# FFN of a macaron block: thirteen experts per register load, y's two sums together, weight planes and heads at other steps, attention's maxima unscaled on ScalarE

## The diff under test

The register loads take 13 tiles instead of 4. VectorE adds both halves of y one after the other, before hT_lo. Four heads instead of two are computed inside the first steps; the planes of w2 are spread over other steps, with the low planes of experts 0 to 2 on GpSimd instead of 5 to 7; the heads' planes begin at step 9 instead of 5, the attention scales move from step 4 to step 8, and ScalarE makes its second and third bias plane before its step 0. In attention ScalarE, not VectorE, multiplies the negated maximum by the unscaling factor.

```diff
--- before.py
+++ after.py
@@ -48,7 +48,7 @@
     SHIFT, RSTD, ID = D, D + 1, D + 2
     R = 12
     SX_BITS, H_BITS, W2_BITS = 4, 8, 15
-    BATCH = 4
+    BATCH = 13
     PLANES = (0, P // 2, 3 * P // 4)
 
     x_rows = x.rearrange("b n d -> (b n) d").rearrange("(p t) d -> p t d", t=T)
@@ -285,9 +285,9 @@
         UNITS = NG * HG
         LAG_T, LAG_AV = 3, 8
         XT_BANK, LOGIT_BANK, WT_BANK, WW_BANK = [0, 1], [2, 3], 4, 5
-        M_BANK = [6, 3, 6, 3, 6, 3, 6, 6]
-        VW_BANK = [7, 2, 7, 2, 7, 2, 7, 7]
-        BEFORE_FFN = H - 2
+        M_BANK = [6, 3, 6, 3, 6, 6, 6, 6]
+        VW_BANK = [7, 2, 7, 2, 7, 7, 7, 7]
+        BEFORE_FFN = H - 4
         LOGITS, RANKS0, RANKS, TOTALS = 0, P, 0, 64
         TOTAL_BANK, PLACE_BANK, RANK_BANK = 1, 0, 7
 
@@ -312,7 +312,7 @@
         ROW_STEP, STAT_STEP, LOGIT_STEP, RANK_STEP = 1, 2, 4, 7
 
 
-        SCALES_AT, NORMS = 4, 3 * P
+        SCALES_AT, NORMS = 8, 3 * P
 
 
         LEAST_EXP = 77
@@ -408,15 +408,15 @@
-        SPLIT_STEP = 5
+        SPLIT_STEP, BIAS_AT = 9, 3
 ...
         W1_PLANES = {0: [3], 1: [4], 2: [5], 3: [6], 4: [7]}
-        W2_HIGHS = {1: [2, 3], 2: [4], 3: [5], 4: [6], 5: [7]}
-        W2_LOWS = {2: [0], 3: [1], 4: [2], 5: [3], 6: [4]}
-        POOL_LOWS = range(5, E)
+        W2_HIGHS = {1: [2], 3: [3], 4: [4], 5: [5], 6: [6], 7: [7]}
+        W2_LOWS = {5: [3], 6: [4], 7: [5], 8: [6], 9: [7]}
+        POOL_LOWS = range(0, 3)
 
 
         STATS_AT, MOMENTS_AT, SHIFT_AT, NORM_AT, TURN_AT, KEEP_AT, SCORES_AT = (SLOTS + k
@@ -611,7 +611,7 @@
                     .then_inc(vw_lo, 1)
 
             def w2_low(e):
-                done = 2 * (e - POOL_LOWS[0])
+                done = 2 * e
                 pool.wait_ge(w2_hi, e + 1)
                 apart(pool, pool_passed)
                 pool.tensor_scalar(W2RAW[:, e, :, :], W2RAW[:, e, :, :], W2S, 1.0, ALU.mult, ALU.mult)\
@@ -626,9 +626,8 @@
                 gather(j)
             for j in range(SLOTS):
                 gather(j + LEAD)
-                if j == R - LEAD - 1:
-                    for e in POOL_LOWS:
-                        w2_low(e)
+                if j in POOL_LOWS:
+                    w2_low(j)
                 for h, part in split_at(j + 5, 1):
                     if part == 1:
                         vw_low(h)
@@ -811,6 +810,10 @@
                 if h == 3:
                     b1_square()
                     bias_high(0)
+                if h == BIAS_AT:
+                    bias_high(1)
+                if h == BEFORE_FFN - 1:
+                    bias_high(2)
 
             def ln_norm(job, tiles_):
                 act.wait_ge(ln_shift, job + 1)
@@ -855,10 +858,10 @@
                         w2_high(1)
                     if r == 1 and m == STAT_STEP + 1:
                         x2T_evac(NG - 1)
-                    if r == 0 and m < 2:
+                    if r == 0 and BEFORE_FFN + m < H:
                         head(BEFORE_FFN + m)
-                    if r == 0 and m in (1, 2):
-                        ww_square(m - 1)
+                    if r == 0 and m in (4, 5):
+                        ww_square(m - 4)
                     if r == 0 and m in W2_HIGHS:
                         for e in W2_HIGHS[m]:
                             w2_high(e)
@@ -872,11 +875,8 @@
                     if r == 0 and m > SCORES_AT:
                         slot(m - SCORES_AT - 1)
 
-                if r == 0:
-                    bias_high(1)
                 slot_norm(0)
                 if r == 0:
-                    bias_high(2)
                     w2_high(0)
                 step(0)
                 if r == 1:
@@ -885,6 +885,9 @@
 
             def slot(n):
                 if unit(n):
+                    act.wait_ge(neg_max, n + 1)
+                    act.activation(NMS[:, n % 4:n % 4 + 1], NM[:, n % 4:n % 4 + 1], ACT.Copy, scale=MUN)\
+                        .then_inc(neg_max_ready, 1)
                     act.wait_ge(neg_max_ready, n + 1)
                     if n >= 4:
                         act.wait_ge(pT_ps, n - 3)
@@ -1326,17 +1329,14 @@
                         dve.wait_ge(s_y, SLOTS * r + j + 1)
                         v.scalar_tensor_tensor(out=row, in0=BK[6 + j % 2][:, 0:D], scalar=YUN, in1=row,
                                                op0=ALU.mult, op1=ALU.add).then_inc(s_yhi, 1)
+                        dve.wait_ge(s_yhi, SLOTS * r + j + 1)
+                        v.scalar_tensor_tensor(out=row, in0=BK[6 + j % 2][:, D:2 * D], scalar=YUN, in1=row,
+                                               op0=ALU.mult, op1=ALU.add).then_inc(s_fin, 1)
                     if live(m, 2):
                         j = m - 2
                         dve.wait_ge(s_hhi, SLOTS * r + j + 1)
                         v.scalar_tensor_tensor(out=HTL[:, j % 3, :], in0=h_bank(j)[:, :], scalar=0.0,
                                                in1=HTH[:, j % 3, :], op0=ALU.max, op1=ALU.subtract).then_inc(s_hlo, 1)
-                    if live(m, 5):
-                        j = m - 5
-                        row = XS[:, j % R, 0:D]
-                        dve.wait_ge(s_yhi, SLOTS * r + j + 1)
-                        v.scalar_tensor_tensor(out=row, in0=BK[6 + j % 2][:, D:2 * D], scalar=YUN, in1=row,
-                                               op0=ALU.mult, op1=ALU.add).then_inc(s_fin, 1)
                     if live(m, 0):
                         dve.wait_ge(s_xhi, SLOTS * r + m + 1)
                         v.scalar_tensor_tensor(out=XTL[:, m % 2, :], in0=BK[m % 2][:, 0:P], scalar=2.0 ** SX_BITS,
@@ -1483,9 +1483,6 @@
                     dve.wait_ge(scores, n + 1)
                     v.tensor_reduce(NM[:, n % 4:n % 4 + 1], score_bank(n)[:, :], AX.X, ALU.max, negate=True)\
                         .then_inc(neg_max, 1)
-                    dve.wait_ge(neg_max, n + 1)
-                    v.tensor_scalar(NMS[:, n % 4:n % 4 + 1], NM[:, n % 4:n % 4 + 1], MUN, None, ALU.mult)\
-                        .then_inc(neg_max_ready, 1)
                 if unit(n - LAG_T - 1):
                     u = n - LAG_T - 1
                     dve.wait_ge(pT_hi, u + 1)
@@ -1638,10 +1635,10 @@
                         e = loaded.pop(j)
                         if r == 0 and j == 0:
                             pe.wait_ge(bias_scaled, 2)
-                        if r == 0 and j < E:
-                            pe.wait_ge(w2_lo, min(j + 1, POOL_LOWS[0]))
                         if r == 0 and j in POOL_LOWS:
-                            pe.wait_ge(w2_lo_pool, 2 * (j + 1 - POOL_LOWS[0]))
+                            pe.wait_ge(w2_lo_pool, 2 * (j + 1))
+                        elif r == 0 and j < E:
+                            pe.wait_ge(w2_lo, j + 1 - len(POOL_LOWS))
                         pe.wait_ge(s_hlo, SLOTS * r + j + 1)
                         if j >= 2:
                             pe.wait_ge(s_fin, SLOTS * r + j - 1)
@@ -1678,9 +1675,9 @@
                             last = three(h_, W1H[:, ds(e1, 1), own], W1L[:, ds(e1, 1), own],
                                          XTH[:, j % 2, :].unsqueeze(1), XTL[:, j % 2, :].unsqueeze(1), False, True)
                         last.then_inc(s_h, 1)
-                    if r == 0 and m < 2:
+                    if r == 0 and BEFORE_FFN + m < H:
                         head_rest(BEFORE_FFN + m)
-                    if r == 0 and m == 3:
+                    if r == 0 and m == SCALES_AT - 1:
                         pe.wait_ge(ctxT_squares, WW_SQUARED)
                         pe.matmul(BK[0][:, NORMS:NORMS + 2], ONES[0:C, :], SQW[0:C, :], start=True, stop=True)\
                             .then_inc(ctxT_norms_ps, 1)
```

## The computation

```python
def ffn(x):                                   # x: (16, 256, 128)
    logits = einsum('bsd,ed->bse', x, gate_w) + gate_b + expert_bias
    top = argmax(logits, axis=-1)             # 8 experts, D_FF = 512
    out = 0
    for e in range(8):
        h = relu(einsum('bsd,df->bsf', x, w1[e]) + b1[e])
        out += (top == e)[..., None] * (einsum('bsf,fd->bsd', h, w2[e]) + b2[e])
    return out

def attn(x, context):                         # 8 heads of 128, every row sees all 512 keys
    q, k, v = split(x @ Wq), split(context @ Wk), split(context @ Wv)
    sim = einsum('hid,hjd->hij', q, k) * 128 ** -0.5
    mean = sim.mean(-1, keepdims=True)
    p = softmax((sim - mean) * 1.5 + mean)
    return merge(einsum('hij,hjd->hid', p, v)) @ Wout + bout

x = x + 0.5 * ffn(layernorm(x))
x = x + attn(layernorm(x), context)
x = x + 0.5 * ffn(layernorm(x))
```

## Where the time went without the edit

| | |
|---|---|
| time, median of 3 runs (lowest to highest) | 750.04 us (749.84 to 751.33) |
| profiled execution: its time, its span | 749.31 us, 747.5 us |
| TensorE busy (matmuls), of the span | 680.0 us, 91% |
| VectorE busy | 623.6 us, 83% |
| ScalarE busy | 514.6 us, 69% |
| GpSimd busy | 342.0 us, 46% |
| 70 to 80 us: TensorE busy, VectorE busy, granted clock | 5.42, 9.03 us, 0.66 |
| 300 to 400 us: TensorE, VectorE, ScalarE busy, granted clock | 96.58, 91.13, 75.66 us, 1.00 |

### Its profile

The page is one execution under the profiler, slowest core; times in us unless marked ns, Lnnn a source line. Parts: engine busy times, 40 slices in busy tenths (PEclk is TensorE's granted clock), DMA queues, the critical chain, the costliest instruction groups (busy, mean ns, idle before and its releaser), DMA issues.

```text
span 747.5 us, 16976 instructions
## 1 busy us (share of the span) xinstructions
PE 680.0 (91%) x5175; PEld 454.4 (61%) x5175; DVE 623.6 (83%) x1854; ACT 514.6 (69%) x1151; POOL 342.0 (46%) x437
## 2 busy tenths in 40 slices
PE   8785988889999999999999999999999998998882
PEld 7664877755555655655656655565565555777771
DVE  7688776889899899899899989989989998586662
ACT  4676666667778767867867777876786876555550
POOL 7054566524334346335435544634633543364443
PEclk9898899999999999999999999999999999999997
DMA  9910143220000000000000000000000010032110
GB/s 250 316 34 10 48 97 89 58 63 11 1 1 2 1 1 16 1 0 12 5 1 8 8 1 2 15 2 1 15 2 1 12 48 0 17 95 63 53 47 5
DMA packets 31029, 26.41 MB, mean 35 GB/s; under 512 B 5001, under 2 KB 26159, under 8 KB 30944
## 3 DMA queue, kind: packets, MB, share of 16 engines
q1 hardware_dynamic: 26496, 18.67, 8.8%
q0 software_dynamic: 3520, 6.40, 3.2%
q10 hardware_dynamic: 928, 0.27, 0.2%
HBM read 15.78 MB, written 10.47 MB: 35 GB/s over the span
## 4 chain that ended last, share of the span: by engine, by line
PE 55%; DVE 31%; issue 5%; SPq 3%; POOL 2%; ACT 1%; DMA 1%; POOLq 0%; DVEq 0%; ACTq 0%
PE bank L1602 11%; PE bank L1604 10%; PE bank L1603 10%; DVE neg_max L1484 9%; DVE probsT_lo L1493 9%; PE bank L1860 8%; PE bank L1652 5%; DVE neg_max_unscaled L1487 3%; PE bank L1677 2%; PE bank L1653 2%; SPq L448 1%; PE bank L1662 1%; DVE hT_lo L1332 1%; POOL rows L642 1%; PE bank L1903 1%
## 5 line engine op out<-in xcount | busy, mean ns | idle before, releaser
L658 POOL TENSOR_SCALAR probs<-probs,row_inv 128x512 f32<-128x512 f32 x256 | 177.1, 692 | 270.1 <-DVE row_inv L1498 268.8
L891 ACT ACTIVATE probs<-bank,neg_max_unscaled,unscale_bits 128x512 f32<-128x512 f32 x256 | 199.0, 777 | 117.2 <-DVE neg_max_unscaled L1487 115.4
L1484 DVE TENSOR_REDUCE neg_max<-bank 128x1 f32<-128x512 f32 x256 | 176.0, 687 | 22.6 <-PE bank L1604 17.1
L1493 DVE TENSOR_TENSOR probsT_lo<-bank,probsT_hi 128x512 f16<-128x512 f32 x256 | 174.5, 682 | 3.8 <-ACT probsT_hi L898 3.7
L1860 PEld LDWEIGHTS bank<-ident,probs 128*128 128x128 f32 x1024 | 126.1, 142 | 64.9 <-issue 18.7
L1860 PE MATMUL bank<-ident,probs 128*128 128x128 f32 x1024 | 155.5, 275 | 8.0 <-DVE probsT_lo L1493 8.0
L898 ACT ACTIVATE probsT_hi<-bank 128x512 f16<-128x512 f32 x256 | 150.3, 587 | 3.3 <-PE bank L1860 3.3
L1602 PE MATMUL bank<-probsT_hi,vw_hi 128*128 128x512 f16 x256 | 98.1, 383 | 7.8 <-DVE probsT_lo L1493 6.7
L1602 PE MATMUL bank<-m_hi,xT_hi 128*128 128x512 f16 x256 | 97.0, 379 | 0.5 <-ACT probs L891 0.4
L1603 PE MATMUL bank<-probsT_lo,vw_hi 128*128 128x512 f16 x256 | 97.3, 380 | 0.0
L1604 PE MATMUL bank<-probsT_hi,vw_lo 128*128 128x512 f16 x256 | 97.3, 380 | 0.0
(11 more groups left out here) (261 smaller groups left out, 1167.5 us busy)
## 6 DMA issues: line engine op xcount, KB each, us to landing
w_raw<-in_L_ffn_w SPq DMA_DIRECT2D x16, 256.0 KB, 5.1
x_packed<-slot_rows SPq DMA_DIRECT2D x39, 65.5 KB
slot_rows<-slots SPq DMA_DIRECT2D x39, 65.5 KB, 1.8
x_stats<-rows SPq DMA_DIRECT2D x4, 524.0 KB, 9.4
rows<-x_packed SPq DMA_DIRECT2D x8, 262.0 KB, 2.7
rows<-in_L_attn_x SPq DMA_DIRECT2D x4, 512.0 KB, 8.2
slot_rows<-x_stats,row_of_slot POOLq DMA_INDIRECT x39, 2.9
out<-slot_rows POOLq DMA_INDIRECT x39, 2.5
```

The costliest lines, as they stand in the source:

```text
L658: pool.tensor_scalar(PR[:, u % 4, :], PR[:, u % 4, :], RI[:, u % 4:u % 4 + 1], 2.0 ** P_BITS, ALU.mult, ALU.mult).then_inc(normed, 1)
L891: act.activation(PR[:, n % 4, :], score_bank(n)[:, :], ACT.Exp, bias=NMS[:, n % 4:n % 4 + 1], scale=MUN, accum_out=SU[:, n % 4:n % 4 + 1]) ...
L1484: v.tensor_reduce(NM[:, n % 4:n % 4 + 1], score_bank(n)[:, :], AX.X, ALU.max, negate=True)\
L1493: v.tensor_tensor(PTL[at], BK[2 + u % 2][:, :].rearrange("p (c q) -> p c q", c=KC), PTH[at], ALU.subtract).then_inc(pT_lo, 1)
```

## A guess before measuring

The prediction took TensorE to set attention's pace, with at most 12.6 us to regain there; 7 (attention) + 5 (first FFN) + 2 (register loads) - 1 (attention's start) = 13 us, from 750 to 737 us, range 729 to 746.

## Timing with the edit

The edit saved 1.5% of the run time.

The kernel after takes 739.69 us (738.08 to 739.96, four runs) against 750.68 us of the kernel before on the same chip: ratio 0.9845, 95% interval 0.9819 to 0.9871, faster by 1.5%. Its profiled execution took 738.08 us, with a span of 736.3 us.

A forecast was written before the change was run, and what follows sets the result against it.

The forecast's parts named there:

- 7 us in attention: Attention: without VectorE's 256 unscaling operations of 214 ns, probsT_lo starts earlier; 7 of TensorE's 12.6 us of waits come back.
- 5 in the first FFN: First FFN: the 5.8 us s_fin wait and 2.3 us bias-plane wait ease, against two more heads; net 5 us.
- 2 from register loads: Both FFNs: seven fewer register loads save 0.8 us in each, about 2 us in all.
- 1 lost at attention's start: Attention's start: the last head planes, four steps later, may make it wait 1 us.
- 12.6 us for a ceiling: Attention: TensorE's own work is unchanged, so no more than its 12.6 us without work can come back.
- the path from maximum to exponential keeps its length: Attention: one short operation replaces another; ScalarE's 115 us idle has room for 256 x 0.2 = 51 us.
- The prediction's strongest way to the other side: Attention: 7 of 32 gapless ScalarE units stretch 0.2 us (11 us), first steps gain nothing; about 755 us; slower given 0.07.
- making the bias planes earlier removes a wait and costs none: First FFN: ScalarE makes the bias planes before its step 0, so VectorE loses a 2.3 us wait.
- Another part: First FFN: TensorE's 5.8 us s_fin wait eases as planes and scales move and the second addition no longer follows hT_lo.
- the price of 0.25 us per register and 0.12 us per load: Register loads: thirteen at once cost about 3.3 us; seven fewer loads save 0.8 us in each FFN.

## Afterwards

### Why the prediction held in sum while two of its terms missed

The prediction was 737 us (729 to 746), from 7 us in attention, 5 in the first FFN, 2 from register loads and 1 lost at attention's start. Measured: 739.7 us against 750.7.

**The main cause is the unscaling of attention's maxima, taken off VectorE.** The prediction said that TensorE paces attention and loses time where it waits for VectorE's low plane of the probabilities. VectorE's short product, 214 ns in each of 256 units, stood ahead of that plane. With this one edit on the old kernel attention fell from 479.5 to 473.6 us and the time to 743.5 us (ratio 0.9909, interval 0.9874 to 0.9943); with it alone undone in the new kernel attention was 479.2 us and the time 747.5 us. When the new kernel also did the product on VectorE, with no reader, it took 753.4 us and attention 485.0 us. The expected 7 us were 6.3. TensorE's listed waits for that plane fell from 12.6 to 7.6 us, by 5.0. The prediction took 12.6 us for a ceiling, and the list is none: with the product on both engines the listed waits were 12.1 us, no more than before, while attention was 5.5 us longer than before. VectorE paced attention more than the prediction said: its share of the chain that ended last fell from 31% to 16% of the span.

**Two sizes inside this term were off and hid behind the net.** The prediction priced ScalarE's product at 0.2 us and said that the path from maximum to exponential keeps its length. It takes 293 ns. With the product on ScalarE, taking it off VectorE is worth 11.8 us (485.0 against 473.2), and with it on VectorE, adding it on ScalarE costs 5.5 us (485.0 against 479.5). In that last step VectorE's waits for ScalarE's high plane rose from 0.4 to 6.1 us. From 300 to 400 us neither engine is far from TensorE's pace. Kernel after (TensorE, weight loads, VectorE, ScalarE, GpSimd busy; granted clock; DMA share, GB/s):

```profile
300.00:400.00 100.00, 97.60 (x579) 58.97 (x579) 86.02 (x223) 90.34 (x224) 45.33 (x62) 1.00 0.01 4
```

VectorE was at 91.13 and ScalarE at 75.66 us before; now it is 86.02 and 90.34, and TensorE's busy time rose from 96.58 to 97.60 us. The prediction's strongest way to the other side had named a cost of this kind, ScalarE units with no gap left that stretch, and priced it at 11 us; a cost exists, at about half, but whether it lies in those units was not looked into.

**The first FFN gained 2.4 us, not 5.** The step that failed is that making the bias planes earlier removes a wait and costs none. VectorE's wait of 2.3 us went, but ScalarE runs in order and now stood 3.8 us at its third bias plane, with the normalization of tile 0 behind it; TensorE waited 6.1 us for that tile. With that plane alone put behind the normalization again, the stage fell to 106.5 us in the one profiled execution, 2.0 of the missing 2.6 us; that the total falls with it was not shown (median 741.7 us, shortest 739.1). Another part held: the longest wait for VectorE's second addition of y, 5.8 us behind planes and scales in one step, fell to 1.6 us. Which of the moved operations did it was not taken apart.

**Register loads were forecast to save 2 us and save nothing.** The step that failed is the price of 0.25 us per register and 0.12 us per load, by which seven loads fewer save 0.8 us in each FFN. It was read from a load of one and a load of four that begins at tile 17. The loads of four that begin at a multiple of four take 0.34 us instead of 1.0, so part of the old loads was cheap already. In the second FFN the eleven loads of before take 7.7 us and the four of after 7.6 us. On the old kernel thirteen per load alone took 754.5 us, slower by 0.5% (interval 0.2% to 0.8%), because of something else the sum left out: in the first FFN of the new kernel the granted clock was 0.54 for 2.2 us behind a stall of 3.4 us, and 1.00 behind one of 1.07 us with four per load; in the second FFN of the old kernel TensorE lost 4.8 us to the lower clock with thirteen and 1.7 us with four (its busy time times what the granted clock lacks of 1.00). That this loss makes the 3.4 us by which that stage grew is read from the traces and was not tested by itself. In the new kernel, with y's two additions side by side, no loss shows: it took 739.7 us with thirteen and 738.7 us with four, its two FFN stages being equal within 0.1 us.

**Attention's start** waits 0.6 us for the last low plane of vw, against 1 us forecast; the wait lies ahead of the first maximum and so in the first FFN's stage. **The second FFN** gained 1.5 us; the prediction had 1 us there, from register loads. The side-by-side additions, which the sum had given no time, are worth 1.1 us there with four per load (113.9 to 112.8 us) and 3.7 us with thirteen (117.6 to 113.9 us). With the unscaling put back on VectorE the stage is 1.2 us longer, but that execution also lost 3.0 us more to the lower clock. So the 1.5 us cannot be shared out between the edits by these runs.

By stages the prediction was 7, 5 and 1 us, and 6.3, 2.4 and 1.5 us were measured: 13 against 10.2. The total held because attention, more than half of it, was sized well. In the second FFN a right size came by luck, since the term that it stood on gave nothing and one that was left out gave about as much.

### What to carry to other kernels

Where two engines pace a stage together, moving a short operation between them is worth the relief of the one less the crowding of the other; read the room of the receiver unit by unit, with the operation's length on that engine, and find the relief by putting the operation back unread. An operation made earlier on an in-order engine is only earlier if its input is: ask what stands behind it while it waits. Joining several small stalls into one long one is not free when TensorE's clock falls behind the long one. Before a price is taken from two loads, read the durations of all of them: here the entry at which a load begins counts for more than the number of loads.

### What the runs showed of the hardware

- The time of a load of consecutive table entries into TensorE's registers depends on the entry at which it begins. Over the eight traces, four entries from 4, 8 or 12 took 0.33 to 0.43 us and one entry from 16 took 0.31 to 0.42 us, but four from 13, 17, 21, 25, 29 or 33 took 1.00 to 1.20 us, nine from 30 2.2 to 2.4 us and thirteen from 17 3.1 to 3.3 us, about 0.25 us per entry. Thirteen from 0 took 1.1 to 1.3 us. All starts of the first kind are multiples of four; why that counts was not tested. TensorE stood still 0.40 us behind such a load of four and 1.07 us behind one of the other kind.
- The load of one entry, 0.31 us by its own record, is shorter than the floor of about 600 ns that the Trainium skill, page "DMA: Bandwidth & Descriptors", section "Latency and other measured facts", states for a `tensor_load`; here the measurement decides.
- The same product on 128x1 takes 214 ns on VectorE and 293 ns on ScalarE.
- In some executions TensorE's first instructions took nearly twice as long on average while the granted clock read 1.00: from 10 to 20 us, 54 instructions in 10.00 us busy in the profiled execution of the old kernel with thirteen tiles per load, 84 in 8.74 us in that of the kernel before. The table came 5.7 us later in it. What decides it was not looked into.
